# Values of two attentions kept 17 columns per head in place of 32

### What does this kernel compute?

```python
# third stage: masked cross attention, keys and values are the context itself
v = ctx_1024.reshape(N, 1601, 16, 16)
k = ctx_1024.reshape(N, 1601, 16, 16)
q = layernorm(x).reshape(N, 512, 16, 16)
energy = einsum('nqhd,nkhd->nhqk', q, k)
energy = where(mask == 0, -1e20, energy)
attn = softmax(energy / sqrt(256), axis=3)
out = einsum('nhql,nlhd->nqhd', attn, v).reshape(N, 512, 256)
x = x + tanh(g_xattn[1]) * (out @ w_out.T + b_out)

# fourth stage, on layernorm(x): attention over itself, and 8 experts
qkv = (x @ W_qkv + b_qkv).reshape(B, S, 3, 16, 16)
attn = softmax(einsum('bqhd,bkhd->bhqk', q, k) / sqrt(16))
attn_out = einsum('bhqk,bkhd->bqhd', attn, v).reshape(B, S, D)
expert_out = einsum('bsd,edf->bsef', x, W_experts) + b_experts
out = attn_out + einsum('bsef,bse->bsf', expert_out, combine)
```

### What does the change do?

The values of the third and the fourth stage are stored with 17 columns for a head, 16 values and one of ones, in place of 32. The weights of these products have 17 columns, and only 17 partitions of each strip of `pv` are written. The array in HBM is laid out by partition, so that a group's values are one contiguous piece per partition and arrive in one transfer in place of two. The second stage keeps 32 columns.

```diff
+SUMMED = SLIM + 1
...
-    ctx_v = np.ones((B, GROUPS, CTX, GROUP, PAD), np.float32)
-    ctx_v[..., :SLIM] = ctx.reshape(B, CTX, GROUPS, GROUP, SLIM).transpose(0, 2, 1, 3, 4)
+    ctx_v = np.ones((B, GROUPS, NKT * CTX_TILE, GROUP, SUMMED), np.float32)
+    ctx_v[:, :, :CTX, :, :SLIM] = ctx.reshape(B, CTX, GROUPS, GROUP, SLIM).transpose(0, 2, 1, 3, 4)
+    ctx_v = ctx_v.reshape(B, GROUPS, NKT, CTX_TILE, GROUP * SUMMED).transpose(0, 1, 3, 2, 4)
...
-        return f"{k}{unit[2] % 2}", 2 if k == "load_v" else 1
+        return f"{k}{unit[2] % 2}", 1
...
-        v_4 = part(wide, 15616, QT, HEADS, PAD)
+        v_4 = part(wide, 15616, QT, HEADS, SUMMED)
...
-        v_3 = part(slim, 10882, 2, NKT, GROUP * PAD)
+        v_3 = part(slim, 10882, 2, NKT, GROUP * SUMMED)
...
-                return v_3[0:kn, g % 2, k, h * PAD:(h + 1) * PAD]
+                return v_3[0:kn, g % 2, k, h * SUMMED:(h + 1) * SUMMED]
...
-                    body, rest_rows = key_rows(t["ctx_v"][b][g])
-                    sp.dma_start(v_3[0:CTX_TILE, g % 2, 0:full, :], body).then_inc(done_sem, 16)
-                    sp.dma_start(v_3[0:tail_rows, g % 2, full, :], rest_rows).then_inc(done_sem, 16)
+                    sp.dma_start(v_3[0:CTX_TILE, g % 2, :, :], t["ctx_v"][b][g]).then_inc(done_sem, 16)
...
-                        last = pe.matmul(pv_of[blk][PAD * h:PAD * h + PAD, :], value_columns(blk, g, k, kn, h),
+                        rows_h = PAD if blk == 2 else SUMMED
+                        last = pe.matmul(pv_of[blk][PAD * h:PAD * h + rows_h, :], value_columns(blk, g, k, kn, h),
                                          exps_tile(blk, b, g, k, h)[0:kn, :], start=k == 0, stop=k == len(tiles_of(blk)) - 1)
...
-                    po.memset((v_2 if blk == 2 else v_4)[:, :, :, SLIM:PAD], 1.0).then_inc(pool_done, 1)
+                    po.memset(v_2[:, :, :, SLIM:PAD] if blk == 2 else v_4[:, :, :, SLIM:SUMMED], 1.0).then_inc(pool_done, 1)
```

More of the change, by code:

```diff
@@ L97, in lay_out @@
     arrays = {
-        "x": a("x"), "ctx_v": ctx_v.reshape(B, GROUPS, CTX, GROUP * PAD), "ctx_k": ctx_k,
+        "x": a("x"), "ctx_v": np.ascontiguousarray(ctx_v), "ctx_k": ctx_k,
         "ctxT": np.ascontiguousarray(ctx.transpose(0, 2, 1)),
```

### What does the profiler show before the change?

How to read it: one execution, slowest core, us unless ns; L and a number is a source line. 1 busy time by engine, 2 the same in 40 slices (tenths; PEclk the granted TensorE clock), 3 DMA queues, 4 the chain that set the end, 5 groups by cost and what they waited for, 6 DMA issues and landing times.

```text
span 3413.1 us, 45107 instructions
## 1 busy us (share of the span) xinstructions
PE 3262.7 (96%) x18335; PEld 1412.6 (41%) x18335; DVE 1980.1 (58%) x4290; ACT 1437.7 (42%) x1645; POOL 955.6 (28%) x469
## 2 busy tenths in 40 slices
PE   7999999999999999999997979899999999999999
PEld 3444444444434444444433752223333334333344
DVE  4444456554555546655574028677777676766446
ACT  3433444445434454344443213454444444545533
POOL 4655555654466444546300001000000000000000
PEclk9999999999999999999998989999999999999989
DMA  3000000000000000000031510211111111110000
GB/s 151 12 13 13 31 11 11 7 12 32 7 21 12 13 28 12 19 13 7 4 110 54 165 56 19 58 50 53 20 31 37 47 29 41 30 40 20 13 19 19
DMA packets 68249, 114.41 MB, mean 34 GB/s; under 512 B 4849, under 2 KB 49545, under 8 KB 67530
## 3 DMA queue, kind: packets, MB, share of 16 engines
q1 hardware_dynamic: 62666, 96.58, 8.9%
q0 software_dynamic: 5376, 14.95, 1.9%
HBM read 101.30 MB, written 16.78 MB: 35 GB/s over the span
## 4 chain that ended last, share of the span: by engine, by line
PE 85%; DVE 6%; ACT 4%; POOL 2%; DMA 1%; issue 1%; ACTq 0%; DVEq 0%; POOLq 0%
PE pv L1161 11%; PE ring L1267 10%; PE ring L1150 9%; PE pv L1288 9%; PE ring L1228 3%; PE ring L1260 3%; PE ring L1131 3%; PE ring L1122 3%; PE ring L1108 3%; PE ring L1147 3%; PE ring L1123 3%; PE ring L1109 2%; PE ring L1273 2%; ACT wide L1435 2%; PE ring L1345 2%; PE ring L1326 2%
## 5 line engine op out<-in xcount | busy, mean ns | idle before, releaser
L1532 POOL TENSOR_TENSOR wide<-wide 124x1024 f32<-124x1024 f32 (+1 forms) x341 | 803.6, 2357 | 180.1 <-ACT wide L1428 142.1
L1435 ACT ACTIVATE wide<-ring 124x1024 f32<-124x1024 f32 (+2 forms) x544 | 528.3, 1022 | 532.2 <-PE ring L1267 529.7
L1651 DVE TENSOR_REDUCE max_a<-ring 128x2 f32<-128x802 f32 x512 | 493.3, 990 | 395.9 <-PE ring L1131 395.6
L1428 ACT ACTIVATE wide<-ring 124x1024 f32<-124x1024 f32 (+1 forms) x416 | 425.0, 1026 | 438.3 <-PE ring L1150 386.0
L1679 DVE CUSTOM_DVE_ANT_0 rest<-ring,slim 128x401 bf16<-128x401 f32 x683 | 374.5, 575 | 119.4 <-PE ring L1228 113.5
L1150 PE MATMUL ring<-wide 64*124 64x512 f32 (+1 forms) x1664 | 424.8, 589 | 0.0
L1161 PE MATMUL pv<-wide 124*64 124x512 f32 (+1 forms) x1664 | 414.0, 613 | 8.2 <-ACT wide L1428 8.2
L1689 DVE TENSOR_REDUCE slim<-ring 128x2 f32<-128x1024 f32 x256 | 307.9, 1221 | 111.2 <-PE ring L1240 109.4
L1267 PE MATMUL ring<-slim 32*128 32x512 f32 x2176 | 350.5, 641 | 3.4 <-ACT wide L1435 2.7
L1502 POOL DMA_DIRECT2D slim<-in_ctx_k x16 | 8.9, 560 | 988.4 <-PE ring L1228 938.0
L1529 POOL TENSOR_TENSOR wide<-wide 124x1024 f32<-124x1024 f32 x31 | 73.0, 2355 | 600.4 <-ACT wide L1428 587.0
(11 more groups left out here) (241 smaller groups left out, 3992.1 us busy)
## 6 DMA issues: line engine op xcount, KB each, us to landing
slim<-in_ctx_k SPq DMA_DIRECT2D x16, 800.5 KB, 4.4
wide<-in_w_pair SPq DMA_DIRECT2D x32, 384.0 KB, 3.1
slim<-in_ctx_v SPq DMA_DIRECT2D x16, 744.0 KB
wide<-in_w SPq DMA_DIRECT2D x16, 512.0 KB, 4.9
wide<-in_we SPq DMA_DIRECT2D x16, 512.0 KB, 3.7
wide<-in_ctxT SPq DMA_DIRECT2D x4, 1601.0 KB, 7.0
slim<-in_ctx_k POOLq DMA_DIRECT2D x16, 400.2 KB, 4.7
wide<-padded_x SPq DMA_DIRECT2D x8, 640.0 KB, 5.2
```

Source lines behind the costliest of these rows:

```text
L1428: sc.activation(exps_a[0:kn, slot_of[unit], :], slot[0:kn, :], ACT.Exp, scale=WIDE ** -0.5).then_inc(scalar_done, 1)
L1435: sc.activation((exps_2 if blk == 2 else exps_34)[0:kn, first + 2 * i:first + 2 * i + 2, :].rearrange("p h n -> p (h n)"), ring_t[0:kn, ba ...
L1532: po.tensor_tensor(sums[0:kn, :], sums[0:kn, :], view, ALU.add).then_inc(pool_done, 1)
L1651: ve.reduce_max(max_a[:, :, q, c], slot.rearrange("p (h n) -> p h n", h=2)[:, :, 0:CHUNK], AX.X).then_inc(vector_done, 1)
```

### What were the times without the change?

| | before |
|---|---|
| times of three runs, us | 3416.55, 3425.77, 3425.16 |
| span of the profiled execution, us | 3413.1 |
| TensorE matmul busy | 3262.7 us (96%) |
| TensorE weight load busy | 1412.6 us (41%) |
| VectorE busy | 1980.1 us (58%) |
| ScalarE busy | 1437.7 us (42%) |
| GpSimd busy | 955.6 us (28%) |
| share of TensorE in the chain that ended last | 85% |
| of it, line 1288 (`pv` of stages two to four) | 9% |
| mean granted clock of TensorE | 0.979 |
| DMA packets, MB | 68249, 114.41 |
| loads of the values of stage three (larger part) | 16 of 744.0 KB |

### What happened to the run time?

Run time stayed within half a per cent, down by 0.17%.

The changed kernel takes 3418.06 us (median of 18 runs, 3411.28 to 3422.13), the kernel before 3423.86 us (18 runs, 3413.51 to 3430.69): a ratio of 0.9983, 95% interval 0.9975 to 0.9990, so 5.8 us less, 3.4 to 8.6 by the interval.

The account below looks back on a forecast made before the run. The prediction took TensorE, busy for 96% of the span, to bound the kernel where the change acts. From 3425.2 us it subtracted 3.5 for weight loads and 1 for waits, giving about 3421 us, range 3407 to 3431.

Parts of the forecast that it names:

- The stream of 512 columns does not depend on the weight columns: Products with the values: 17 weight columns leave TensorE's stream alone, with matmul records lasting 611 ns at 32 columns.
- four strips of 17 still run side by side: Four heads' strips in a tile, 0.99 us before, stay side by side because each still starts at a strip.
- The feared loss of the overlap: Strips of 17 stop running side by side; tiles take four times 0.85 us, kernel about 4120 us; unlikely, slower side 0.12.
- A load gets 13 ns shorter: Weight load of the value products: 0.87 ns a column, so about 13 ns less for 15 columns.
- The first load of a tile is exposed and gives all of it: Third and fourth stages: only each tile's first load seems exposed, 3.5 us over 272 tiles; all 2,176 exposed, 28 us.
- No product waits for the loads of values: Loads of values fall from 12.8 to 7.0 MB, but no product waited for them.
- smaller ones may shorten the waits for the experts' rows: Waits of 13.6 and 11.5 us may shrink if transfers collide with the first values: 0 to 2 us, summed as 1.
- the sum: Time before, 3425.2 us, less 3.5 for weight loads and 1 for waits, about 3421 us.
- About 3421 us, most likely within 0.3%: Whole kernel: 3421 us, range 3407 to 3431; within 0.3% 0.70, faster by more 0.18, slower by more 0.12.
- the main term: Shorter first weight load in each of 272 tiles, 13 ns each, 3.5 us in all.
- their microsecond: The 1 us summed for shorter waits for the experts' rows, from a count of 0 to 2 us.

### Why was the prediction right?

The main cause that the runs show is the shorter weight load of the products with the values. With 17 columns a load takes 95 ns in place of 108. A stretch of 49 tiles at full clock takes 223.39 us in place of 223.74, 7.1 ns a tile, and a later one of 48 tiles 222.95 us in place of 223.39, 9.2 ns a tile; for the 272 tiles of the third and fourth stages that makes, by estimate, 1.9 to 2.5 us. The first stretch keeps 223.40 us when only the products are narrowed and the loads stay large, and 223.74 us when only the loads are small; it follows the columns, 223.55 us at 24 and 223.04 us at 1.

The second part is about 1.3 us. In the kernel before, TensorE waited 1.35 us for an expert's weights, whose transfer stood in SyncE's queue behind a load of values that took 12.10 us to issue. The wait is in all three traces with the large loads (1.35, 1.58 and 0.94 us, with 32, 17 and 24 weight columns) and in none of the five with the small ones.

Together this is 3.2 to 3.8 us of the measured 5.8 us (3.4 to 8.6), so at the low end of its interval. The rest is not located and is within what the falls of the clock, the time lost at 1.2 GHz, differ from kernel to kernel. Span times granted clock, averaged over runs, takes the falls out only roughly: it is 2.1 to 3.3 us lower in the kernels with 17 columns, with an error of about 0.7 us each, and does not tell the two parts apart.

Point by point:

- **The stream of 512 columns does not depend on the weight columns, and four strips of 17 still run side by side.** Right: records of 609 ns (611 before), a tile of 0.98 us (0.99). The feared loss of the overlap, a kernel of about 4120 us, did not come. (That price was itself not worked out evenly: 272 x 2.6 us on top of 3425 gives 4132 us, and four times 0.85 us less the 0.99 us of a tile gives 2.4 us a tile and about 4080 us.)
- **A load gets 13 ns shorter.** Right: 108 to 95 ns, and 81 ns with a single column.
- **The first load of a tile is exposed and gives all of it, 272 x 13 ns = 3.5 us.** This is the step that failed: the term was too large, since a tile gained 7.1 to 9.2 ns and not 13, 1.9 to 2.5 us in all. With one column the load was 27 ns shorter and the tile 14 to 18 ns, so a tile gains half to two thirds of what a load loses. How the eight loads of a tile share this was not tried.
- **No product waits for the loads of values; smaller ones may shorten the waits for the experts' rows, counted as 1 us.** The size came out and the place did not: the waits for the rows were 13.6 and 12.3 us after, 13.6 and 11.5 us before. What went was the 1.35 us for an expert's weights, held up in SyncE's queue. No product waited for the values themselves, but one waited for what was queued behind them. As far as the runs show it is when the weights are issued that counts, and not bytes or pieces as such: with a second transfer in small pieces behind each load the kernel moved 114.50 MB, issued the weights in time and had no such wait, and took 3418.45 us, against 3417.99 us for the changed kernel on the same chip. (The loads fell from 13.1 MB, 1601 x 16 pieces of 512 bytes, not from 12.8; the page's total fell by 6.1 MB.)
- **The clock was left out of the sum.** Its falls, the time lost at 1.2 GHz, moved the time between kernels by more than the change itself does. Small loads with 32 columns took 3414.20 us and large loads with 17 took 3423.48 us, beside 3420.07 us for the kernel before: both on the wrong side of what their steady stretches say. Their falls took 71.7 and 83.8 us, those of before 77.7 us.
- **About 3421 us, most likely within 0.3%.** It came to 3418.06 us, 0.17% under before. The sum was 4.5 us; what the traces show of it is 3.2 to 3.8 us, 1.0 to 1.6 us less in the weight loads and 0.3 us more in the waits, and the rest up to 5.8 us is not located. The mechanism of the main term was right. That the time fell so near is partly luck: the waits gave their microsecond at a place that was not named, and the clock, which was not in the sum, could have moved it by several microseconds either way.

Why the falls differ is open. The changed kernel had falls of 77.8 and 77.9 us in two measurements, its copy with more traffic 77.3 us, and the kernel before 77.7 and 79.7 us on two chips, while the half-changes had 71.7 and 83.8 us. So they look more like a property of a program's timing than of a chip, but no run moved the idle moments alone.

### What carries over to other kernels?

Fewer weight columns shorten a weight load, by 0.87 ns a column here, but where 512 columns stream past the weights only a part of that reaches the tile (7 to 9 of 13 ns), so price it by a stretch of the trace at full clock and not by the load's record. When a change is worth a thousandth of the time, compare such a stretch, and span x granted clock over many runs, before giving a cause: in this case two half-changes had times that pointed to the wrong cause with intervals clear of 1. And ask of a transfer not only which product waits for it, but what stands behind it in its queue: here a load of values that nothing waited for took 12.10 us to issue, and a product waited 1.35 us for the weights behind it. As long as what stands behind comes in time, bytes and small pieces are worth nothing: with them put back by a second transfer the kernel took 3418.45 us against 3417.99.

### What was not expected of the hardware?

The same idle moments of 0.93 and 0.85 us were followed by the clock of 1.2 GHz at once in one kernel, later in another and not at all in a third (mean granted clock 0.77, 0.92 and 1.00 in the 22 us around them). The Trainium skill, "TensorE: Matmul & The Clock Gate", section "The HAM clock gate (the "warmup" mystery)", says that the half rate is the default and that activity lifts it; the traces agree in so far as these falls come right behind idle moments. Between kernels whose tiles differ by nanoseconds the sum of the falls differed by up to 12 us (71.7 to 83.8).

The load time of these float32 weights fits a straight line, about 80 ns + 0.87 ns a column (81, 95, 101, 108 and 136 ns at 1, 17, 24, 32 and 64 columns), so that nearly all of a narrow load is its fixed part.

The issue of a single DMA can hold SyncE's queue for 12 us (12.10 us for a load of values before, 0.35 us for its smaller copy after), and everything queued behind it moves with it. With more traffic put back, other issues took the 12.04 and 11.34 us, those of the load of keys and of an expert's rows.
